# Flamingo block pair on one core: first loads in another order, low parts of the context on VectorE, first weight tiles reordered

**Profiler page.** One profiled execution on the slowest core, in us unless ns is written; L12 is line 12 of the kernel. 1 busy time (PEld: TensorE's weight loads), 2 busy tenths in 40 slices (PEclk: granted clock), 3 DMA queues, 4 the chain that ended last, 5 costly groups with the idle time before them and its releaser, 6 DMA issues.

```text
span 854.1 us, 12573 instructions
## 1 busy us (share of the span) xinstructions
PE 762.6 (89%) x3904; PEld 604.8 (71%) x3912; DVE 636.6 (75%) x1202; ACT 465.0 (54%) x1168; POOL 331.2 (39%) x298
## 2 busy tenths in 40 slices
PE   2799988666668887999999999999999999998998
PEld 2577866542334566888888888888888888887875
DVE  4489999937887637778777777777877778768755
ACT  3656645433343566665665656656656566655520
POOL 2356666325675535322333223332233322334320
PEclk9699998969997998999999999999999999999999
DMA  8633342133000020301213102103103102200002
GB/s 294 218 124 111 122 136 93 74 120 126 1 2 0 1 75 9 115 25 58 67 26 87 44 18 86 49 13 88 48 13 111 37 1 62 50 0 1 1 2 99
DMA packets 52246, 55.71 MB, mean 65 GB/s; under 512 B 7576, under 2 KB 33304, under 8 KB 52192
## 3 DMA queue, kind: packets, MB, share of 16 engines
q1 hardware_dynamic: 52192, 55.09, 20.4%
HBM read 44.59 MB, written 10.49 MB: 64 GB/s over the span
## 4 chain that ended last, share of the span: by engine, by line
PE 59%; DVE 2%; ACT 1%; issue 1%; POOL 1%; POOLq 0%; ACTq 0%; DVEq 0%
PE c_o L181 7%; PE c_o L180 7%; PE c_q L179 7%; PE c_o L179 7%; PE c_q L181 7%; PE c_q L180 7%; PE c_s L1551 6%; PE c_pt L1558 3%; PE c_ot L179 2%; PE c_ot L181 2%; PE c_ot L180 2%; PE c_o L1679 0%; DVE stats L209 0%; DVE x_res L1419 0%; PE c_q L1632 0%
## 5 line engine op out<-in xcount | busy, mean ns | idle before, releaser
L1259 POOL TENSOR_TENSOR pn<-pr,rinv 128x512 f32<-128x512 f32 x64 | 66.6, 1041 | 327.2 <-DVE rinv L1400 327.2
L1305 ACT ACTIVATE pr<-sc_m,nmax 128x128 f32<-128x128 f32 x256 | 99.7, 391 | 80.1 <-DVE nmax L1395 80.1
L179 PE MATMUL c_o<-wo_hi,oT_hi 128*128 128x512 f32 x256 | 101.5, 396 | 2.1 <-DVE oT_lo L1414 2.1
L181 PE MATMUL c_o<-wo_hi,oT_lo 128*128 128x512 f32 x256 | 101.7, 397 | 0.0
L180 PE MATMUL c_o<-wo_lo,oT_hi 128*128 128x512 f32 x256 | 101.2, 395 | 0.0
L179 PE MATMUL c_q<-xT_hi,split 128*128 128x512 f32 x240 | 100.9, 421 | 0.0
L181 PE MATMUL c_q<-xT_hi,split 128*128 128x512 f32 x240 | 95.3, 397 | 0.0
L180 PE MATMUL c_q<-xT_lo,split 128*128 128x512 f32 x240 | 94.5, 394 | 0.0
L151 DVE TENSOR_TENSOR r_cos<-c_q,tab 128x512 f32<-128x512 f32 x60 | 41.5, 691 | 63.4 <-ACT r_swap L141 63.4
L146 POOL TENSOR_TENSOR r_sin<-r_swap,tab 128x512 f32<-128x512 f32 x64 | 82.6, 1291 | 10.2 <-ACT r_swap L141 9.2
L1323 ACT ACTIVATE oT_hi<-c_ot 128x512 fp32r<-128x512 f32 x64 | 38.3, 599 | 87.9 <-PE c_ot L181 87.8
(11 more groups left out here) (284 smaller groups left out, 1953.0 us busy)
## 6 DMA issues: line engine op xcount, KB each, us to landing
raw<-in_L_xattn_wq_dram SPq DMA_DIRECT2D x32, 256.0 KB, 4.3
wo_raw<-in_L_xattn_wo_dram SPq DMA_DIRECT2D x28, 256.0 KB, 2.7
kt_scratch<-k_rot SPq DMA_DIRECT2D x16, 256.0 KB, 2.1
v_scratch<-v_out SPq DMA_DIRECT2D x16, 256.0 KB, 2.5
raw<-kt_scratch SPq DMA_DIRECT2D x8, 512.0 KB, 3.6
raw<-v_scratch SPq DMA_DIRECT2D x8, 512.0 KB, 5.0
raw<-in_L_ffn_w_down_dram SPq DMA_DIRECT2D x8, 344.0 KB, 3.8
raw<-in_L_ffn_w_gate_dram SPq DMA_DIRECT2D x10, 256.0 KB, 4.0
```

Of the source, the lines that this page charges most:

```text
L179: pe.matmul(out_ap, lhs[0], rhs[0], start=start, stop=False)
L181: return pe.matmul(out_ap, lhs[1], rhs[0], start=False, stop=stop)
L1259: pool.tensor_tensor(pn[:, :, :], pr[:, :, :], rinv[:, :].unsqueeze(2).broadcast_to([P, R, S]), ALU.mult).then_inc(s_nrm, 1)
L1305: last = act.activation(pr[:, h, :], sc_m[:, h, :], ACT.Exp, bias=nmax[:, 1, h:h + 1], scale=L1_SCALE, accum_out=rsum[:, h:h + 1])
```

**Timings so far.**

| | before |
|---|---|
| median of 3 runs | 856.89 us (855.12 to 858.15) |
| profiled execution, own time | 855.91 us |
| profiled execution, span | 854.1 us |
| mean granted clock of TensorE | 0.958 |
| TensorE busy | 762.6 us (89%) |
| VectorE busy | 636.6 us (75%) |
| ScalarE busy | 465.0 us (54%) |
| GpSimd busy | 331.2 us (39%) |

**Task.**

```python
x = x + tanh(g_xattn[0]) * xattn0(ctx, ctx, layernorm(x))   # softmax(ctx . ln(x)^T / sqrt(128)) over keys, times ctx
x = x + tanh(g_ffn[0]) * ffn0(layernorm(x), w_gate, w_up, w_down)
    # MX linear: blocks of 32, weights rounded to fp4 with one power-of-two scale per block, inputs to fp6
x = x + tanh(g_xattn[1]) * xattn1(layernorm(x), ctx, ctx, mask, wq, wk, wv, wo)
    # K = rope(ctx @ wk), V = ctx @ wv, 8 heads of 128; Q of 32 heads
x = x + tanh(g_ffn[1]) * ffn1(layernorm(x), ...)            # base linear plus sparsemax-routed LoRA
```

**Modification.** The loads of the beginning come in the order: weight tile 0, x[0], ctx[0..3], tile 1, ctx[4..7], x[1], the first half of `wk` and `wv`, tile 2. Before, they came as tile 0, x[0], ctx[0..1], tiles 1 and 2, ctx[2..3], x[1], `wk` and `wv`, ctx[4..7]. The low part of the context is one subtraction on VectorE, bank minus high part, in place of a TensorE matmul and a ScalarE copy; it stands behind the weight work of steps 0 and 1. The block scales of tiles 1 and 2 are computed behind those subtractions, tile 2's behind the splits of `wk` and `wv` too. On ScalarE, the magnitudes of tile 0 come after the first four high parts, the high and low parts of the first normalized x come around the split of `wk`, and the split of `wv` comes last in step 1.

```diff
                     load_w(0)
                     sp.dma_start(x_res[:, 0, :], x[0]).then_inc(s_x[0], 16)
-                    for b in range(2):
+                    for b in range(4):
                         sp.dma_start(ctx_sb[:, b, :], ctx_in[b]).then_inc(s_ctx[b], 16)
                     load_w(1)
-                    load_w(2)
-                    for b in range(2, 4):
+                    for b in range(4, B):
                         sp.dma_start(ctx_sb[:, b, :], ctx_in[b]).then_inc(s_ctx[b], 16)
                     sp.dma_start(x_res[:, 1, :], x[1]).then_inc(s_x[1], 16)
                     load_kv(0)
-                    for b in range(4, B):
-                        sp.dma_start(ctx_sb[:, b, :], ctx_in[b]).then_inc(s_ctx[b], 16)
+                    load_w(2)
...
                 @blk.scalar
-                    magnitudes(0)
-                    def split_ctx_lo(b):
-                        act.wait_ge(s_ctrem, b + 1)
-                        act.activation(xT_lo[:, :, b * P:(b + 1) * P], by_chunk(b_ctx[b % 4][:, :]), ACT.Copy).then_inc(s_ctlo, 1)
+                    def x_hi(b):
+                        act.wait_ge(s_xT, b + 1)
+                        need(act, s_sim, b)
+                        act.activation(xb_hi[:, :, :], by_chunk(bt[:, :]), ACT.Copy).then_inc(s_xhi, 1)
                     for t in range(STEPS):
                         if t < 2:
                             for b in range(4 * t, 4 * t + 4):
                                 split_ctx(b)
-                            for b in range(4 * t, 4 * t + 4):
-                                split_ctx_lo(b)
+                        if t == 0:
+                            magnitudes(0)
                         if t < B:
                             need(act, s_xT, t)
                             ln_apply(act, x_res[:, t, :], xn[:, :])
+                        if 0 <= t - 1 < B:
+                            x_hi(t - 1)
                         if t == 1:
                             split_k()
+                            x_lo(0)
+                            magnitudes(1)
                             split_v(0)
-                        if 0 <= t - 1 < B:
-                            (x_hi(t - 1), written out)
...
-                        if 0 < t - W0 + 1 < NT:
+                        if 1 < t - W0 + 1 < NT:
                             magnitudes(t - W0 + 1)
...
-                        elif 0 <= t - 1 < B:
-                            x_lo(t - 1)
...
                 @blk.vector
-                    for t in (0, 1):
+                    def split_ctx_lo(b):
+                        dve.wait_ge(s_cthi, b + 1)
+                        toks = slice(b * P, (b + 1) * P)
+                        dve.tensor_tensor(xT_lo[:, :, toks], by_chunk(b_ctx[b % 4][:, :]), xT_hi[:, :, toks].bitcast(F32),
+                                          ALU.subtract).then_inc(s_ctlo, 1)
+                    def all_scales(t):
                         block_max(t)
                         inverse_scale(t, scale(t, exponents(t)))
+                    all_scales(0)
                     for t in range(STEPS):
...
-                        if 0 <= w < NT - 2:
+                        if 0 < w < NT - 2:
                             block_max(w + 2)          # likewise exponents, scale and inverse_scale
...
                         if 0 <= w < NT:
                             off_grid(w, a)
+                        if t < 2:
+                            for b in range(4 * t, 4 * t + 4):
+                                split_ctx_lo(b)
+                        if t == 0:
+                            all_scales(1)
                         if t == 1:
                             split_k_lo()
                             split_v_lo(0)
+                            all_scales(2)
...
                 @blk.tensor
                                 transposed(pe, b_ctx[b % 4], ctx_sb[:, b, :]).then_inc(s_ctT, 1)
-                            pe.wait_ge(s_minus, 1)
-                            for b in range(4 * t, 4 * t + 4):
-                                pe.wait_ge(s_cthi, b + 1)
-                                less_high(pe, b_ctx[b % 4], xT_hi[:, :, b * P:(b + 1) * P]).then_inc(s_ctrem, 1)
...
                         if 0 <= b1 < B:
+                            pe.wait_ge(s_minus, 1)
                             pe.wait_ge(s_xhi, b1 + 1)
                             less_high(pe, bt, xb_hi[:, :, :]).then_inc(s_xrem, 1)
```

More of the change, by code:

```diff
@@ L338, in build @@
                 s_khi, s_vhi, s_klo, s_vlo = sem("s_khi"), sem("s_vhi"), sem("s_klo"), sem("s_vlo")
-                s_ctT, s_cthi, s_ctrem, s_ctlo = sem("s_ctT"), sem("s_cthi"), sem("s_ctrem"), sem("s_ctlo")
+                s_ctT, s_cthi, s_ctlo = sem("s_ctT"), sem("s_cthi"), sem("s_ctlo")
                 s_kmm, s_kswap, s_kt1, s_kt2, s_krot = (sem(n) for n in ("s_kmm", "s_kswap", "s_kt1", "s_kt2", "s_krot"))
```

**Estimate beforehand.** The prediction took VectorE to bound the first stage from step 2 on. Waits given back, 11.5 us, less 5.5 us of subtractions, net 6.0 us: 856.9 - 6.0 = 850.9 us, range 847.5 to 854.5 us, 8 times in 10.

**After the run.** About level: a run takes 0.41% less time than it did.

The changed kernel takes 852.79 us (median of 7 runs, 852.11 to 854.07), the kernel before 856.47 us (7 runs, 855.12 to 858.31). The ratio is 0.9959 with a 95% interval of 0.9947 to 0.9971: a gain of 3.7 us, or 0.4%.

A forecast was written before the change was run, and what follows sets the result against it.

The forecast's parts named there:

- bound by VectorE from step 2 on: First stage: VectorE is busy 9.76 of 10 us from 70 us on, 19.67 of 20 us at 120 to 140 us.
- 7.80 us for the high parts of `wk`: Before step 2: VectorE idles because ScalarE starts these only at 27.63 us, behind eight context splits; the change gives it back.
- Lets VectorE reach step 2 sooner: Start of the first stage: whatever does this should carry to the stage's end; net gain 6.0 us.
- 3.71 us for the first scores: VectorE's wait for the first sequence's scores, at 36.75 us; they should be ready when it asks, giving this back.
- the contexts standing behind `wk` and `wv` in the queue: Load queue: the last four context loads come last, so ScalarE's splits of them delay `wk` to 27.63 us.
- ScalarE's start at about 20 us: ScalarE can start the high parts of `wk` then, estimated from 20.66 us, when this much data had landed before.
- that gives back 7.80 + 3.71 = 11.5 us: VectorE's two waits, for the high parts of `wk` and the first scores, are both removed: 11.5 us gained.
- eight subtractions, about 0.69 us each, together 5.5 us: Cost on VectorE of taking over the context's low parts, each reading a bank; set against the 11.5 us.
- Carries to the end: What VectorE gains before step 2 lasts to the first stage's end, later stages unchanged; net 6.0 us.
- a chance of 0.84: Whole kernel: probability given to its being faster by over 0.3%; within 0.3% got 0.11, slower 0.05.

**Why the prediction was right, and which of its terms were not.**

**What bounds the stage.** The prediction said that the first stage is bound by VectorE from step 2 on, so that what VectorE gains before step 2 carries to its end. The runs bear it out. Over seven changed kernels, the start of step 4 came 3.3, 4.1, 4.7, 4.8, 5.5, 5.8 and 7.9 us earlier than before, and the times fell by 3.0, 3.3, 3.7, 4.8, 5.5, 6.1 and 7.8 us.

**The main cause.** The change is 3.7 us faster because the first layer's scores are ready when VectorE asks for them: before, it waited 3.71 us for those of the first sequence and 2.12 us for those of the second, after it 0 and 1.64 us. These 4.2 us are most of the 4.7 us gained at step 4. The long wait, 7.80 us for the high parts of `wk`, is gone too, but the work in its place takes about as long, and VectorE begins step 2 at 31.50 us instead of 31.89. In sum, not counting the first load, VectorE waited 16.1 us ahead of step 4 before the change and 2.4 us after it. Of these 13.7 us, 5.2 went into the low parts of the context that it took over and 3.9 into operations that GpSimd held up. "Lets VectorE reach step 2 sooner", the prediction's words for the gain, is thus true of 0.4 us; the rest is won inside steps 2 and 3.

**The waits: named rightly, one of their reasons only half.** The prediction counted 7.80 us for the high parts of `wk` and 3.71 us for the first scores, and both are gone. It put them down to the contexts standing behind `wk` and `wv` in the queue and to ScalarE's order. For the scores either is enough. With the loads reordered and nothing else the kernel took 851.74 us and waited for no scores; with everything but the loads it took 853.22 us. With only ScalarE's order changed, the high part of the first x ahead of the split of `wk` and its low part ahead of that of `wv`, it took 853.71 us and waited 0.4 us for scores; the kernel before took 856.5 us. Both remove the same two waits, so these do not count twice. That the gains of the two, 4.8 and 3.0 us, add up to the 7.8 us of the kernel that has both orders, the scales in their new places and the low parts where they were (848.87 us), does not show that they are independent: that kernel begins step 2 at 29.45 us, the two others at 32.57 and 33.00 us, later than before the change. What the new places of the scales bring by themselves was not tested; with the loads reordered and the scales of tile 2 still ahead of the splits, VectorE waited 5.02 us for that tile.

**ScalarE's start at about 20 us: hit, for another reason.** The prediction took it from when the data would have landed. ScalarE started on `wk` at 19.95 us, but it did not wait for `wk`: its last wait, 1.76 us to 18.76 us, was for GpSimd's scale of the second layernorm, which follows VectorE's statistics. That the estimate fell on the right time is partly luck.

**Size of the waits, too small.** The step "that gives back 7.80 + 3.71 = 11.5 us" left out 1.47, 1.00 and 2.12 us of waits nearby, and 2.4 us of waits stayed or were new. It should have been 13.7 us.

**The cost of the low parts: the term that failed.** The prediction took "eight subtractions, about 0.69 us each, together 5.5 us". The subtractions themselves cost 5.2 us. But VectorE's other operations now fell on top of GpSimd's: one weight operation went from 1.22 to 2.96 us, four subtractions from 2.50 to 3.55 us, two more from 1.28 to 2.36 us, together 3.9 us. That this is GpSimd and not the DMA traffic was shown twice. With the weight operation moved off GpSimd's, by changing the order on VectorE alone, it took 1.23 us in the same DMA traffic (368 GB/s against 365) and the kernel took 850.47 us. With GpSimd's share of the `wv` split given to VectorE, the four subtractions took 2.48 us, VectorE was done earlier although it did more, and the kernel took 851.01 us. Not all of the 3.9 us comes from the low parts, though: with these back on the other two engines the weight operation still took 2.97 us, and only the subtractions were free, at 2.50 and 1.29 us. The Trainium skill's page "SBUF — State Buffer", section "Who interferes with whom", states the rule: a VectorE instruction with two inputs in SBUF contends with a GpSimd instruction that reads SBUF, and one with at most one such input, outside the two-port modes, does not. By that rule, the low parts, which read one input from PSUM, are free of it, and the trace agrees: 0.68 us under a GpSimd operation of 1.92 us.

**The net of the low parts.** The prediction treated their move as part of what makes the gain. With the low parts back on TensorE and ScalarE, and all else as in the change, the kernel took 848.87 us, 3.9 us less than the change. ScalarE then starts on `wk` at 22.13 us instead of 19.95, and VectorE waits more before step 2, 5.3 us in four places instead of 0.7 us, of which 1.09 us are for `wk`. But it has 5.2 us less work and 2.1 us less of standing behind GpSimd, and begins step 2 at 29.45 us instead of 31.50. The 2.05 us cost more on the way. In the change TensorE, done with its products for K at 32.5 us as in the other kernel, stands idle for 2.64 us in step 2 instead of 0.50 us, as the normalized x comes later from VectorE, GpSimd and ScalarE. Its granted clock was 1.00 up to 35 us and 0.50, which is 1.2 GHz, from 36 to 38 us, and VectorE waited 1.64 us for the second scores. So 2.05 us at step 2 are 3.2 us at step 4 (49.03 against 52.24 us).

**"Carries to the end": nearly.** 4.7 us gained at step 4 were 3.7 us in the median. The two profiled executions are only 1.8 us apart (855.91 and 854.07 us, the second the slowest of its seven). Between these two, 1.3 us are lost in the last unit of K, after the wait for the last weight tile. These are the start of that tile's transposes and the first copy of the unit, before:

```profile
173.78 1.35 PE L815 MATMUL a_bw<-ident,w_q 128*128 128x128 bf16 x11 [5.93 <-DVE w_q L671]
...
178.87 0.60 ACT L584 ACTIVATE r_swap<-a_bc 64x512 f32<-64x512 f32 x1 [2.24 <-PE a_bc L181]
```

and after:

```profile
169.08 1.36 PE L821 MATMUL a_bw<-ident,w_q 128*128 128x128 bf16 x11 [5.92 <-DVE w_q L666]
...
175.51 0.59 ACT L581 ACTIVATE r_swap<-a_bc 64x512 f32<-64x512 f32 x1 [3.58 <-PE a_bc L181]
```

The first point is 4.70 us earlier, the second 3.36 us. TensorE had been idle for 5.9 us in both and went on at a granted clock of 0.50. In the windows of 2 us the clock is back at 1.00 from 176 us on in the kernel after and from 178 us on in the kernel before, only 2 us apart. Whether this is the us that the median lacks stays open: the profile of the kernel with the low parts back loses 0.9 us in the same place, and yet its median fell by 7.8 us of the 7.9 gained at step 4.

**The outcome.** 852.79 us lies in the range of 847.5 to 854.5 us and on the side that was given a chance of 0.84, but the likeliest time, 850.9 us, took the gain for 6.0 us and it was 3.7 us: the waits were taken too small by 2.2 us, the cost of the low parts by 3.6 us, and 1 us was lost behind. That the miss was 1.9 us and not more is partly luck, as the first two errors offset each other.

**What to carry to other kernels.**

Where one engine bounds a stage, list all its waits ahead of the steady part, and undo the cheapest first: here the order of a few loads alone (4.8 us), or of a few operations on ScalarE alone (3.0 us), was worth about as much as the whole change (3.7 us). The longest wait need not be the one that counts: the 7.80 us were filled up again, and the 5.8 us behind them made the gain. Work moved onto the bounding engine to fill its waits is not free once another piece of the change has taken these waits away; price each piece with the others in place. And when VectorE's idle time closes, look at what GpSimd does in the same window, since an operation with both inputs in SBUF that cost 1.2 us alone can cost 3.

**What the runs showed of the hardware.**

VectorE and GpSimd did not share here, one waited out the other: a VectorE operation of 1.22 us that began 0.03 us behind a GpSimd operation of 1.91 us took 2.96 us, and the GpSimd operation kept its 1.91 us. It goes the other way too: in the kernel after, GpSimd's small multiplication of 0.19 us took 0.82 us while VectorE was in a two-input operation until 18.61 us. In the kernel with the low parts ahead, a VectorE operation with one bf16 input in SBUF and a constant also waited, 0.81 us instead of 0.42.

A gap of a few microseconds in TensorE's work went with the lower clock, and one below a microsecond did not. In step 2, TensorE's gap before the products for V was 2.64 us in the change, 3.78 us with the `wv` split off GpSimd and 4.49 us with the low parts ahead of the weight work, and in all three the granted clock was 0.50 from 36 to 38 us. It was 0.50 us with the low parts back on TensorE and ScalarE, 0.72 us with the old order of loads and 0.79 us with the new order of loads alone, and there the clock was 1.00 in the windows of 2 us behind the gap. After the 2.64 us one product came each 0.43 us, after the 0.50 us one each 0.23 us, the pace of 2.4 GHz. In all three with the long gap VectorE then waited 1.63 or 1.64 us for the second scores, so being late with what TensorE waits for can come back as a wait of one's own.
